# Cross attention and decoder in one program, with rows normalised a batch at a time

**Profile.** The page is one execution under the profiler, slowest core; times in us unless marked ns, Lnnn a source line. Parts: engine busy times, 40 slices in busy tenths (PEclk is TensorE's granted clock), DMA queues, the critical chain, the costliest instruction groups (busy, mean ns, idle before and its releaser), DMA issues.

```text
span 1810.3 us, 21692 instructions
## 1 busy us (share of the span) xinstructions
PE 1703.6 (94%) x8829; PEld 1420.5 (78%) x8829; DVE 721.3 (40%) x1111; ACT 756.9 (42%) x940; POOL 851.1 (47%) x299
## 2 busy tenths in 40 slices
PE   4899999999999973999999999999999999999999
PEld 3788888888888852788887888888888888887877
DVE  3667768586776668110120221202203012037523
ACT  2587777777777762222122122221221212222221
POOL 0387777878777862243434434334344443450010
PEclk9999999999999985899999999999999999999999
DMA  9155655656565623232232322233323243221023
GB/s 325 38 177 188 198 178 186 191 188 195 169 197 167 193 81 102 70 97 70 93 93 93 93 71 98 86 93 93 93 93 93 70 141 91 93 94 47 24 70 117
DMA packets 178357, 219.29 MB, mean 121 GB/s; under 512 B 4160, under 2 KB 102464, under 8 KB 176224
## 3 DMA queue, kind: packets, MB, share of 16 engines
q1 hardware_dynamic: 178288, 218.32, 38.5%
HBM read 209.92 MB, written 8.39 MB: 121 GB/s over the span
## 4 chain that ended last, share of the span: by engine, by line
PE 58%; DVE 2%; ACT 1%; issue 0%
PE sf_ps L708 18%; PE sf_ps L710 17%; PE sf_ps L709 17%; PE sf_ps L1419 2%; PE sf_ps L1533 1%; PE sf_ps L1440 1%; PE sf_ps L693 1%; DVE normed L680 0%; PE sf_ps L1426 0%; DVE rs_w L668 0%; ACT sa_q_t L1087 0%; DVE h_lo L1193 0%; ACT normed L1152 0%; PE sf_ps L1585 0%; PE sf_ps L1586 0%
## 5 line engine op out<-in xcount | busy, mean ns | idle before, releaser
L1008 POOL TENSOR_TENSOR w_lo<-raw,w_hi 128x2048 fp32r<-128x2048 f32 x77 | 354.2, 4599 | 568.9 <-ACT w_hi L1057 568.9
L372 POOL TENSOR_TENSOR xa_nat_lo<-xa_raw_a,xa_nat_hi 128x1024 fp32r<-128x1024 f32 (+1 forms) x112 | 267.5, 2409 | 129.7 <-ACT xa_nat_hi L386 129.7
L522 DVE TENSOR_TENSOR xa_ct_lo<-xa_ps_t,xa_ct_hi 128x833 fp32r<-128x833 f32 (+1 forms) x256 | 252.9, 988 | 186.0 <-ACT xa_ct_hi L411 102.9
L708 PE MATMUL sf_ps<-h_hi,w_hi 128*128 128x512 f32 x800 | 316.7, 396 | 1.4 <-DVE h_lo L1193 1.4
L710 PE MATMUL sf_ps<-h_hi,w_lo 128*128 128x512 f32 x800 | 312.3, 390 | 0.0
L709 PE MATMUL sf_ps<-h_lo,w_hi 128*128 128x512 f32 x800 | 312.2, 390 | 0.0
L411 ACT ACTIVATE xa_ct_hi<-xa_ps_t 128x833 fp32r<-128x833 f32 (+1 forms) x256 | 214.8, 839 | 151.8 <-PE xa_ps_t L572 104.9
L1254 DVE TENSOR_TENSOR rows<-rows,sf_ps 128x512 f32<-128x512 f32 x128 | 87.9, 687 | 427.5 <-PE sf_ps L710 427.5
L1057 ACT ACTIVATE w_hi<-raw 128x2048 fp32r<-128x2048 f32 x77 | 147.3, 1913 | 240.4 <-PE sf_ps L710 240.4
L372 POOL TENSOR_TENSOR xa_nat_lo<-xa_raw_b,xa_nat_hi 128x1024 fp32r<-128x1024 f32 x88 | 210.8, 2403 | 56.0 <-ACT xa_nat_hi L386 53.0
L708 PE MATMUL sf_ps<-w_hi,o_hi 128*128 128x512 f32 x528 | 208.0, 394 | 6.1 <-ACT sa_q_t L1087 4.1
(11 more groups left out here) (194 smaller groups left out, 2245.8 us busy)
## 6 DMA issues: line engine op xcount, KB each, us to landing
xa_raw_a<-in_ctx SPq DMA_DIRECT2D x32, 1536.0 KB
xa_raw_b<-in_ctx SPq DMA_DIRECT2D x32, 1536.0 KB, 7.1
raw<-in_L_attn_w_q SPq DMA_DIRECT2D x32, 1024.0 KB, 5.8
raw<-in_L_attn_w_o SPq DMA_DIRECT2D x30, 1024.0 KB, 5.0
raw<-in_L_attn_w_k SPq DMA_DIRECT2D x8, 1024.0 KB, 5.2
raw<-in_L_attn_w_v SPq DMA_DIRECT2D x8, 1024.0 KB, 5.2
xa_xq<-in_x SPq DMA_DIRECT2D x8, 512.0 KB, 5.8
xa_raw_a<-in_ctx SPq DMA_DIRECT2D x32, 128.0 KB
```

Source lines behind the costliest of these rows:

```text
L372: pool.tensor_tensor(nat_lo[0:p, u % NAT, :, :], src, nat_hi[0:p, u % NAT, :, :].bitcast(F32), ALU.subtract).then_inc(nat_pool, 1)
L522: i = dve.tensor_tensor(ct_lo[:, t % RING, 0:w], ps_t[:, t % RING, 0:w], ct_hi[:, t % RING, 0:w].bitcast(F32), ALU.subtract)
L708: pe.matmul(out, hi, mov_hi, start=first, stop=False)
L1008: pool.tensor_tensor(w_lo[:, n, :], raw[:, n, :], w_hi[:, n, :].bitcast(F32), ALU.subtract).then_inc(w_lo_done, 1)
```

**Old kernel.**

| what | value |
|---|---|
| time, median of 3 | 1811.14 us |
| the profiled execution's own time | 1812.09 us |
| its span in the profile | 1810.3 us |
| TensorE matmul busy | 1703.6 us (94%) |
| VectorE, ScalarE, GpSimd busy | 721.3, 756.9, 851.1 us |
| mean granted TensorE clock | 0.978 of full |
| HBM read, written | 209.92 MB, 8.39 MB |

**Task.**

```python
x = x + _L0_xattn_ref(_layernorm(x), ctx_4096)          # softmax(q k^T) k, keys are also the values
x = x + _L0_attn_ref(_layernorm(x), w_q, w_k, w_v, w_o) # 32 heads of 128, 8 key/value heads, causal, 64 rows a batch
x = x + _L0_ffn_ref(_layernorm(x), A_w, B_w, Wq_w, keys)# top 16 of 64 experts of rank 8
return x
```

**Change tried.** The two functions no longer open programs of their own. Each returns five functions, one for each engine, and one block calls both in turn; PSUM and the identity are shared. In cross attention, batches 0 to 5 are finished in `xr`, stored to `x1`, then normalised in place and stored to a second scratch, `x1_norm`. In the last batch three normalised tiles are loaded (`ahead`), and batch 6 is loaded into the first half of the fourth row tile, whose second half the last batch writes directly. The rows themselves are loaded from `x1` during the first projections. The rest of the diff is indentation and `rows[:, r, ...]` written as `rows[r][...]`.

```diff
+OUT_END = {b: GROUP_STEP[HALVES * b + 1, NCOL - 1] for b in range(B - 1)}
+LINKS_AT = {OUT_END[b] + 5 + n: (b, n) for b in range(B - 2) for n in range(6)}
+OUT_AT = {OUT_END[b] + 11 + n: (b, n) for b in range(B - 2) for n in range(2)}
+STORE_AT = {OUT_END[b] + 14: b for b in range(B - 2)}
+NEXT_AT = {OUT_END[b] + (17 if b < B - 2 else 7): b for b in range(B - 1)}
...
 # cross attention, SyncE
-                    elif x == 0 and c == 2:
-                        for r in range(RT - 1):
-                            for i in range(NCOL):
-                                sp.wait_ge(stored[i], 16 * (B - 2))
-                            sp.dma_start(x1_rows[:, r, :], x1[r * P:(r + 1) * P, :]).then_inc(rows_in, 16)
+                elif x == 0 and c == 0:
+                    for i in range(NCOL):
+                        sp.wait_ge(stored[i], 16 * (B - 1))
+                    sp.dma_start(x1_tiles[RT - 1][0:LQ, :], x1[(B - 2) * LQ:(B - 1) * LQ, :]).then_inc(sixth_in, 16)
+                elif x == 0 and c == 1:
+                    sp.wait_ge(norm_stored, 16 * (B - 2))
+                    for r in range(RT - 1):
+                        sp.dma_start(x1_ahead[r][:], x1_norm[r * P:(r + 1) * P, :]).then_inc(ahead_in[r], 16)
...
-                        sp.dma_start(x1[b * LQ:(b + 1) * LQ, column(c)], acc[0:LQ, column(c)]).then_inc(stored[c], 16)
-                        if c == NCOL - 1 and b + 1 < B:
-                            load_rows(b + 1, xr, xr_in)
+                    sp.dma_start(x1[b * LQ:(b + 1) * LQ, column(c)], xr[:, column(c)]).then_inc(stored[c], 16)
+            if t in STORE_AT:
+                b = STORE_AT[t]
+                sp.wait_ge(out_norm, 2 * (b + 1))
+                sp.dma_start(x1_norm[b * LQ:(b + 1) * LQ, :], xr[:]).then_inc(norm_stored, 16)
+            if t in NEXT_AT:
+                b = NEXT_AT[t]
+                if b < B - 2:
+                    sp.wait_ge(norm_stored, 16 * (b + 1))
+                for c in range(NCOL):
+                    sp.wait_ge(stored[c], 16 * (b + 1))
+                load_rows(b + 1, xr, xr_in)
...
 # cross attention, ScalarE
-                        if b:
-                            act.wait_ge(stored[c], 16 * b)
...
+            if t in OUT_AT:
+                b, half = OUT_AT[t]
+                if half == 0:
+                    act.wait_ge(out_stats, b + 1)
+                for c in range(2 * half, 2 * half + 2):
+                    act.wait_ge(stored[c], 16 * (b + 1))
+                part = xr[:, half * D // 2:(half + 1) * D // 2]
+                act.activation(part, part, ACT.Identity, bias=out_rs[:, 4:5], scale=out_rs[:, 0:1]).then_inc(out_norm, 1)
...
 # cross attention, VectorE
+            home = xr[:, column(c)] if b < B - 1 else x1_tiles[RT - 1][LQ:P, column(c)]
+        def out_row_stats(b, c):
+            dve.wait_ge(finished, NCOL * b + c + 1)
+            if b == B - 1:
+                i = dve.bn_stats(row_bn[:, RT - 1, c, :], x1_tiles[RT - 1][:, column(c)])
+            else:
+                i = dve.bn_stats(out_bn[:, c, :], xr[:, column(c)])
+            if c == NCOL - 1:
+                link(i)
...
+            for gh, c in groups_before(t, 4):
+                if gh % HALVES == 1 and gh // HALVES != B - 2:
+                    out_row_stats(gh // HALVES, c)
+            if t in LINKS_AT:
+                ob, n = LINKS_AT[t]
+                if n == 0:
+                    out_norm_links = out_links()
+                for i in range(2):
+                    ins = next(out_norm_links, None)
+                    if ins is not None:
+                        link(ins)
...
-                if t == ALL_STEPS - 1:
-                    dve.wait_ge(rows_in, 16 * (RT - 1))
-                    for r in range(RT - 1):
-                        for c in range(NCOL):
-                            dve.bn_stats(row_bn[:, r, c, :], x1_rows[:, r, column(c)])
...
 # decoder, SyncE
+        for s, n in over.splits:
+            sp.wait_ge(s, n)
...
+                if isinstance(g, int) and g == 0 and n == 1:
+                    sp.wait_ge(over.products, over.products_n)
...
                         sp.wait_ge(nt_done, NORM_T)
                         sp.dma_start(wq_sb[:], wq_w).then_inc(wq_in, 16)
+                    for c in range(NCOL):
+                        sp.wait_ge(over.stored[c], 16 * (B - 1))
+                    for r in range(RT - 1):
+                        sp.dma_start(rows[r][:], x1[r * P:(r + 1) * P, :]).then_inc(rows_in, 16)
                         sp.dma_start(keys_sb[:], keys).then_inc(wq_in, 16)
...
 # decoder, ScalarE
+        split(0, 0)
+        for n in range(RT - 1):
+            first_high(n)
+        act.wait_ge(x1_ln_ready, 1)
+        act.activation(normed[:, 0, 0:D // 2], rows[RT - 1][:, 0:D // 2], ACT.Identity, bias=shift[:, RT - 1:RT],
+                       scale=rs_w[:, 0, RT - 1:RT]).then_inc(x1_norm_act, 1)
+        for n in range(RT - 1, NORM_T):
+            first_high(n)
+            if n == 2 * RT - 1:
+                split(0, 1)
...
 # decoder, VectorE
+        for ins in row_rsqrt_steps(dve, row_bn, mv, rs_w, RT - 1):
+            link(ins)
+        dve.tensor_scalar(shift[:, RT - 1:RT], mv[:, RT - 1, 0:1], rs_w[:, 0, RT - 1:RT], -1.0,
+                          ALU.mult, ALU.mult).then_inc(x1_ln_ready, 1)
+        dve.tensor_scalar(normed[:, 0, D // 2:D], rows[RT - 1][:, D // 2:D], mv[:, RT - 1, 0:1], rs_w[:, 0, RT - 1:RT],
+                          ALU.subtract, ALU.mult).then_inc(x1_norm_dve, 1)
...
 # decoder, TensorE
-            for n in range(NORM_T):
-                if n % QUADS == 0:
-                    pe.wait_ge(norm_ready, n // QUADS + 1)
-                if n >= 2:
-                    pe.wait_ge(nt_lo, n - 1)
-                rows_transpose_slot(pe, n, normed, ident, ps_mm, n % 2).then_inc(nt_done, 1)
-            pe.wait_ge(nt_lo, NORM_T)
+        def first_rows(q):
+            for r in range(RT):
+                n = RT * q + r
+                if q:
+                    pe.wait_ge(nt_lo, n - RT + 1)
+                elif r < RT - 1:
+                    pe.wait_ge(over.ahead_in[r], 16)
+                if r == RT - 1 and q % 2 == 0:
+                    pe.wait_ge(x1_norm_dve if q else x1_norm_act, 1)
+                src = ahead[r] if r < RT - 1 else normed[:, 0, :]
+                for c in range(4 * q, 4 * q + 4):
+                    i = pe.transpose(ps[:, 2 + r, c % 4 * P:(c % 4 + 1) * P], src[:, c * P:(c + 1) * P], ident[:])
+                i.then_inc(nt_done, 1)
+
+        first_rows(0)
+        first_rows(1)
...
                 for c in range(DC):
+                if isinstance(g, int) and g == 0 and n == 0 and c % 4 == 0:
+                    pe.wait_ge(nt_lo, RT * (c // 4 + 1))
+                    if 4 <= c < 12:
+                        first_rows(c // 4 + 1)
```

More of the change, by code:

```diff
@@ L3 @@
 from contextlib import ExitStack
+from dataclasses import dataclass
 F32 = mybir.dt.float32
@@ L159, in groups_before @@
     return GROUPS_AT.get(t - ago, [])
+OUT_END = {b: GROUP_STEP[HALVES * b + 1, NCOL - 1] for b in range(B - 1)}
[3 more added lines that the diff above has]
+NEXT_AT = {OUT_END[b] + (17 if b < B - 2 else 7): b for b in range(B - 1)}
+@dataclass
+class Over:
+    products: object
+    products_n: int
+    splits: list
+    ahead_in: list
+    stored: list
@@ L162, in kernel_program @@
 def kernel_program(nc, x, ctx, w_q, w_k, w_v, w_o, a_w, b_w, wq_w, keys, out):
     x1 = nc.dram_tensor("x1_scratch", (ROWS, D), F32, kind="Internal").ap()
[L164 to L168, removed]
+    x1_norm = nc.dram_tensor("x1_norm_scratch", ((RT - 1) * P, D), F32, kind="Internal").ap()
@@ new lines, in kernel_program, with _ @@
+    stack = ExitStack()
+    with stack:
+        row_bn = stack.enter_context(nc.sbuf_tensor("row_bn", [P, RT, NCOL, 6], F32))
+        ps = stack.enter_context(nc.psum_tensor("ps", [P, 8, 512], F32))
+        ident = nc.alloc_sbuf_tensor_at("ident", [P, P], F32, offset=IDENT_AT)
+        ident_ready = stack.enter_context(nc.semaphore("ident_ready"))
+        rows = [nc.alloc_sbuf_tensor_at(f"rows{r}", [P, D], F32, offset=at) for r, at in enumerate(ROWS_HOME)]
+        ahead = [nc.alloc_sbuf_tensor_at(f"ahead{r}", [P, D], F32, offset=at) for r, at in enumerate(AHEAD_HOME)]
+        over, cross = cross_attention(nc, stack, x.rearrange("b q d -> (b q) d"), ctx, x1, x1_norm, ps, ident, ident_ready,
+                                      rows, ahead, row_bn, FREE_AT)
+        rest = decoder(nc, stack, x1, w_q, w_k, w_v, w_o, a_w, b_w, wq_w, keys, ps, ident, ident_ready, rows, ahead, row_bn,
+                       DECODER_AT, over, out.rearrange("b q d -> (b q) d"))
+        block = stack.enter_context(nc.Block())
+        @block.sync
+        def _(sp):
+            cross[0](sp)
+            rest[0](sp)
+        @block.gpsimd
+        def _(pool):
+            make_identity(nc, pool, ident, ident_ready)
+            cross[1](pool)
+            rest[1](pool)
+        @block.scalar
```

(345 more changed lines are left out.)

2022 lines of the change are left out of this document (831 added, 1191 removed).

**Outcome.** The kernel needs nearly the same time, 0.34% less.

| | before | after |
|---|---|---|
| time, median | 1811.39 us (9 runs, 1809.6 to 1814.68) | 1805.87 us (9 runs, 1804.06 to 1808.08) |
| ratio | | 0.9966, 95% interval 0.9956 to 0.9976 |
| span of the profiled execution | 1810.3 us | 1803.4 us |
| mean granted TensorE clock | 0.978 | 0.981 |
| HBM read, written | 209.92, 8.39 MB | 212.54, 11.01 MB |

The account below looks back on a forecast made before the run. TensorE was taken to bound cross attention (544.3 of 560 us busy), with a gap between the stages after it. 31 - 5 - 4 - 1 = 21 us won; 1811 - 21 = 1790 us, between 1782 and 1800.

Parts of the forecast that it names:

- the gap between the stages: Between cross attention's last product and the end of the first projection: ending near 714 us instead of 745.4, 31 us won.
- the extra work of six batches: In cross attention: VectorE about 5 us and ScalarE about 2 us a batch, against 15.7 us TensorE slack; 4 us charged.
- the key table queued behind three row loads: After the first projection: TensorE waits for the table behind three 1 MB loads, about 5 us lost.
- statistics in VectorE's ending: At the end of cross attention: the last batch's statistics, put into VectorE's ending, cost 1 us.
- The rival: Six batches' new work, some 7 us each, wholly in TensorE's feeding chain: 42 lost, 25 won, about 1828 us; slower 0.04.

**Why the prediction was wrong.**

The kernel gained 5.5 us instead of 21 because cross attention became 15.5 us longer, where 4 were charged, and because the wait for the key table cost 8.8 us with the clock behind it, where 5 were charged. The main cause is the first: ScalarE's new normalisations stood right ahead of an operation that TensorE waits for.

- **That the gap between the stages bounds the kernel there, and is worth 31 us: right.** From the last product of cross attention to the end of the first projection the kernel took 61.3 us before and 30.0 us after. The way there differed in two points that cancel. The fourth tile's transposes began 10.8 us behind the last product, not 7.4: the first weight load was issued only at 700.35 us, when all products were done, and ScalarE, which had to split that weight first, waited 4.5 us for it. Against that, the transposes ran mostly at 2.4 GHz (twelve in 1.47 us, where eight took 1.94 before). That the sum came out at 31 is in this part luck. The rows behind the first point, SyncE's issue and ScalarE's wait in the changed kernel:

```profile
700.35 0.38 SPq L1021 DMA_DIRECT2D raw<-in_L_attn_w_k  x1
```

```profile
705.65 1.91 ACT L1124 ACTIVATE w_hi<-raw 128x2048 fp32r<-128x2048 f32 x1 [4.51 <-DMA raw<-in_L_attn_w_k]
```

- **That the extra work of six batches costs 4 us in all, since TensorE has only 15.7 us of slack there: this step failed, and it is the main cause of the outcome.** Cross attention ended 15.5 us later. The charge was drawn from busy sums, while the cost came from one place: ScalarE's two normalisations of 1.23 us each stood right ahead of its copy of half the scores, on which VectorE's addition and then TensorE's next scores wait. TensorE's wait there grew from 0.42 to 1.97 us in six batches (9.3 us), and in five of the six the granted clock fell to 1.2 GHz for about 3 us behind it (81.72 us a batch instead of 78.70, of which 1.45 us each is the clock). Together 16.6 us; the stage's ending was 1.1 us shorter than before (from the last transposes of exponentials to the last product: 653.18 to 684.06 us before, 669.76 to 699.56 after). The operation was also priced too low, at 1.02 us from a plain copy; in the kernel before, normalisations of 1024 columns on ScalarE, later in the decoder, took 1.24 us each. With the same work three and two steps earlier the wait was 0.74 us, the clock stayed up, and the kernel took 1790.75 us instead of 1805.87. With the two operations left out, and VectorE's new work, the second store and the reloads kept, it took 1787.46 us.
- **That TensorE waits about 5 us for the key table queued behind three row loads: right in the mechanism, too small in the size.** The wait was 5.5 us, but the sixteen small transposes behind it took 1.89 us instead of 1.17, and the next twelve matmuls ran at half clock (from there to the last matmul the kernel took 2.55 us more): 8.8 us in the trace. With only the 4 KB load put ahead of the three 1 MB loads the kernel took 1798.16 us, 7.7 less. The load landed after 2.4 us instead of 9.1. The Trainium skill, "DMA: Bandwidth & Descriptors", section "Queues, rings and completion order", states that each DMA engine takes the descriptors of a ring in their order; these two times agree.
- **That statistics in VectorE's ending cost 1 us: not seen.** The stage's ending took 29.8 us after and 30.9 before, with the last products at full clock after and at half before; TensorE's two waits on VectorE in it grew by 0.11 us each (1.47 to 1.58 and 3.03 to 3.14). Behind the last product VectorE had the fourth tile's statistics and small operations ready at 706.34 us, and ScalarE began to normalise its half only at 709.04, so what they cost there was hidden behind the late weight load.
- **The rival, that all new work of the six batches falls on TensorE's feeding chain (42 us, a slower kernel):** of ScalarE's 2.5 us a batch 1.55 did, with a clock penalty on top; VectorE's part, some 3.6 us a batch (398.83 against 377.12 us busy between 80 and 640 us, with ScalarE's operations left out), cost about 0.1 us. The truth lay between, and the stated range of 1782 to 1800 us had no room for it.

The sum that holds is 31.3 - 15.5 - 8.8 = 7.0 us in the profiled executions, 5.5 us in the medians. Both losses are in where the work was put: with both moved the kernel took 1784.56 us, 25.5 us below the kernel before beside it (1810.1), so the change is worth that much where its new work is well placed.

**What to carry to other kernels.**

Cost added work on an engine that is not the bottleneck by the instruction that stands behind it in that engine's order, not by its busy sum: find the operation that the bottleneck engine waits for latest, and keep the steps ahead of it free. The same 2.5 us of work cost about 3 us a batch in one place and about 0.3 us two to three steps earlier. A small load that something waits for goes ahead of large ones that nothing needs yet. And a longer wait of TensorE has to be priced with the clock behind it, which here added 1.45 us to most of the 1.97 us waits and 3.3 us to the one of 5.5.

**What the runs showed of the hardware.**

- **Behind waits of about 2 us the clock fell in most cases, but not always.** The 1.97 us wait was followed by half clock in five of six batches of the changed kernel, and again in five of six with only the key table's load moved, while waits of 0.74 us and less, at the same place with the same work around them, never were; nor were the six waits of 1.3 to 1.4 us on the exponentials in the same stage, in any of the six kernels. A 2.01 us wait in the feed-forward part was followed by full clock before, after, with the normalisations earlier and with them left out, and by half clock with the key table's load moved and with both moves; what decides between the two is not shown. The Trainium skill, "TensorE: Matmul & The Clock Gate", section "What's actually happening", says that the clock follows how busy the engine has been lately; the trace agrees in kind. The two outcomes of the same wait, in the profile:

```profile
1750.26 0.50 PE L777 MATMUL ps<-w_hi,o_hi 128*128 128x512 f32 x1 [2.01 <-DVE ff_z L1374]
1750.59 0.39 PE L778 MATMUL ps<-w_lo,o_hi 128*128 128x512 f32 x1
```

  This is the changed kernel, at 0.39 us a matmul; with the table's load moved the matmuls behind the same 2.01 us took 0.63. Such an outcome moved the time by about 1.6 us, which a prediction of single microseconds has to allow for.
- **A normalisation of 64 rows by 1024 on ScalarE took 1.23 us**, where the plain copy of 128 rows by 1024 took 1.05; the normalisation of 128 rows by 1024 in the kernel before took 1.24, so half the rows cost no less.
